# Ten score maxima moved into the value projection, and the fold's first stage regrouped

**Trace summary.** How to read it: one execution, slowest core, us unless ns; L and a number is a source line. 1 busy time by engine, 2 the same in 40 slices (tenths; PEclk the granted TensorE clock), 3 DMA queues, 4 the chain that set the end, 5 groups by cost and what they waited for, 6 DMA issues and landing times. The chain is left out here.

```text
span 1495.6 us, 22377 instructions
## 1 busy us (share of the span) xinstructions
PE 1448.1 (97%) x7681; PEld 1077.8 (72%) x7696; DVE 928.9 (62%) x1841; ACT 609.5 (41%) x1007; POOL 545.7 (36%) x455
## 2 busy tenths in 40 slices
PE   7999989999999999999999999999999999999887
PEld 5788768788888888888888785555555457777554
DVE  6887887855544554554243475766666468667664
ACT  5343455622431341243121114555556636442544
POOL 0333243302430441143152223444444576104773
PEclk9999999999999999999999998999999999999999
DMA  6111447503330431131445888677775464844337
GB/s 211 43 58 57 173 152 250 198 28 102 113 95 0 158 95 55 45 124 58 176 145 178 243 236 226 185 198 191 199 194 150 163 223 167 324 175 139 102 103 242
DMA packets 105226, 223.37 MB, mean 149 GB/s; under 512 B 9328, under 2 KB 35312, under 8 KB 104240
## 3 DMA queue, kind: packets, MB, share of 16 engines
q1 hardware_dynamic: 101392, 211.96, 44.3%
q0 software_dynamic: 3744, 10.23, 2.2%
HBM read 157.54 MB, written 64.36 MB: 148 GB/s over the span
## 5 line engine op out<-in xcount | busy, mean ns | idle before, releaser
L969 POOL TENSOR_TENSOR ff_w_lo<-ff_raw,ff_w_hi 128x1024 fp32r<-128x1024 f32 x64 | 153.5, 2399 | 219.6 <-ACT ff_w_hi L999 205.4
L115 PE MATMUL op_bank<-ff_x_hi,ff_w_lo 128*128 128x512 f32 x512 | 199.4, 390 | 0.0
L117 PE MATMUL op_bank<-ff_x_hi,ff_w_hi 128*128 128x512 f32 x512 | 199.4, 389 | 0.0
L116 PE MATMUL op_bank<-ff_x_lo,ff_w_hi 128*128 128x512 f32 x512 | 199.4, 389 | 0.0
L1239 DVE TENSOR_TENSOR ff_h_lo<-ff_hf,ff_h_hi 128x512 f32 (+1 forms) x64 | 146.3, 2286 | 53.7 <-ACT ff_h_hi L1127 53.4
L2075 ACT ACTIVATE at_pt<-at_st 128x512 f32<-128x512 f32 (+1 forms) x286 | 145.0, 581 | 71.5 <-PE at_st L2118 69.9
L1384 DVE CUSTOM_DVE_ANT_0 mx_mx<-mx_mx,mx_mask 128x128 f32<-128x128 f32 (+2 forms) x200 | 101.5, 517 | 40.6 <-PE mx_mx L1372 39.4
L999 ACT ACTIVATE ff_w_hi<-ff_raw 128x1024 fp32r<-128x1024 f32 x64 | 67.8, 1061 | 118.4 <-PE op_bank L117 115.9
L115 PEld LDWEIGHTS op_bank<-ff_x_hi,ff_w_lo 128*128 128x128 f32 x512 | 96.1, 188 | 20.2
L116 PEld LDWEIGHTS op_bank<-ff_x_lo,ff_w_hi 128*128 128x128 f32 x512 | 96.2, 188 | 20.0
L117 PEld LDWEIGHTS op_bank<-ff_x_hi,ff_w_hi 128*128 128x128 f32 x512 | 96.2, 188 | 19.9
(11 more groups left out here) (478 smaller groups left out, 3441.0 us busy)
## 6 DMA issues: line engine op xcount, KB each, us to landing
ff_raw<-in_Wug SPq DMA_DIRECT2D x64, 512.0 KB, 3.7
at_raw<-in_expert_gu SPq DMA_DIRECT2D x16, 704.0 KB, 7.7
mx_qp<-q_hi SPq DMA_DIRECT2D x12, 512.0 KB, 6.5
mx_kp<-k_hi SPq DMA_DIRECT2D x12, 512.0 KB, 10.9
at_raw<-in_expert_d SPq DMA_DIRECT2D x8, 768.0 KB, 9.6
expert_gu_bf<-at_cast SPq DMA_DIRECT2D x16, 352.0 KB, 5.7
ex_e_gu<-expert_gu_bf SPq DMA_DIRECT2D x8, 704.0 KB, 8.3
tm_ln_res<-in_x SPq DMA_DIRECT2D x4, 1024.0 KB, 5.4
```

Source lines behind the costliest of these rows:

```text
L115: pe.matmul(out, cut_l(ll), cut_r(rh), start=first, stop=False, **kw)
L116: pe.matmul(out, cut_l(lh), cut_r(rl), start=False, stop=False, **kw)
L117: return pe.matmul(out, cut_l(lh), cut_r(rh), start=False, stop=last, **kw)
L969: pool.tensor_tensor(w[j][1][:, :, :, :], raw[:, j], f32(w[j][0][:, :, :, :]), ALU.subtract)\
```

**Timings so far.**

| what | us |
|---|---|
| median of 3 runs | 1499.97 (1498.73 to 1501.67) |
| profiled execution, its time | 1497.31 |
| its span | 1495.6 |
| TensorE busy | 1448.1 (97%) |
| VectorE busy | 928.9 (62%) |
| ScalarE busy | 609.5 (41%) |
| GpSimd busy | 545.7 (36%) |
| start to start of 512-column matmuls in the projection | 0.23 |
| VectorE for one piece, 128 to 512 columns (with the accumulator's read where it masks) | 0.43 to 0.84 |
| one value tile without pieces on TensorE | 2.75 |

**Task.**

```python
x = fwht(x * SU_dp) / SCALE            # length-2048 Hadamard transform
x = x @ W_down.T * (Wscale_dp * SCALE)
...
qkv = x @ qkv_w.T + qkv_b
q, k = _rope(q), _rope(k)              # 16 heads of 32, 2 batches of 1024 tokens
scores = einsum('bhqd,bhkd->bhqk', q, k) / sqrt(D)
attn = softmax(where(causal, scores, -inf))
out = einsum('bhqk,bhkd->bqhd', attn, v)
```

**Change tried.** Pieces 0 to 9 of unit 1 (all in its first head, with 128, 256, 384, 512, 512, 128, 512, 256, 512 and 384 columns) are made in the last block's third and fourth value tiles, eight in the one and two in the other. Unit 0's attention then makes 38 pieces in its first ten steps, as the other units do. The fold's first stage is grouped as 2, 2, 3, 3, 3, 3 tiles instead of 3, 3, 3, 3, 3, 1, and the four stores of its result cover 4, 6, 3 and 3 tiles instead of 6, 6, 3 and 1.

```diff
     START = NCH // 2
-    GROUP, RING = 3, 5
-    GROUPS = -(-NCH // GROUP)
-    STORED = [6, 12, 15, NCH]
+    GROUPS, RING = (2, 2, 3, 3, 3, 3), 5
+    STORED = [4, 10, 13, NCH]
     STORE_AFTER = [5, 7, 9, 9]
...
-        return range(g * self.GROUP, min((g + 1) * self.GROUP, NCH)) if g >= 0 else range(0)
+        return range(sum(self.GROUPS[:g]), sum(self.GROUPS[:g + 1])) if g >= 0 else range(0)
...
+FRONT = 10
...
+    EARLY = {TURN + 1: (2, 2, 2, 2), TURN + 2: (2, 0, 0, 0)}
+
+    def early_at(i, n, k):
+
+        if i < NB - 1 or n not in EARLY:
+            return ()
+        first = sum(sum(EARLY[m]) for m in EARLY if m < n) + sum(EARLY[n][:k])
+        return range(first, first + EARLY[n][k])
...
                     if pieces:
                         mx.piece(pe, 0, 0, 0, pieces[k])
+                    for of in early_at(i, n, k):
+                        mx.piece(pe, 1, 1, 0, of)
...
+                for k in range(KT):
+                    for of in early_at(i, n, k):
+                        mx.top(dve, 1, of)
                 if i == NB - 1 and n == TURN:
                     mx.join(dve, 0)
                 dve.wait_ge(done, i * N + n + 1)
...
-                begin = FRONT if u else 0
-                count = NP - begin
-                lo, hi = (begin + count * sum(SHARES[:n]) // sum(SHARES) for n in (s, s + 1))
+                count = NP - FRONT
+                lo, hi = (FRONT + count * sum(SHARES[:n]) // sum(SHARES) for n in (s, s + 1))
```

More of the change, by code:

```diff
@@ L1457, in qkv @@
     ONES_AFTER = [KT, NQK - 1]
+    EARLY = {TURN + 1: (2, 2, 2, 2), TURN + 2: (2, 0, 0, 0)}
+    assert sum(map(sum, EARLY.values())) == FRONT and TURN + 2 == N - 1
+    def early_at(i, n, k):
[3 more added lines that the diff above has]
+        return range(first, first + EARLY[n][k])
     def stage(sp, i):
@@ L1876, in attend @@
     PAIR = 2
-    TURN_STEP, FRONT = 9, 10
+    TURN_STEP = 9
     SHARES = (4, 3, 4, 3, 4, 3, 4, 4, 5, 4)
```

**Effect.** The kernel needs nearly the same time, 0.37% less.

The kernel after the change took 1493.90 us (median of 4 runs, 1491.24 to 1494.22), the kernel before 1499.35 us in the same comparison (1497.55 to 1501.67): ratio 0.9963, 95% interval 0.9951 to 0.9976, faster by 5.5 us. That lies 0.9 us under the range that was given. In a second comparison (see the experiments) the same change took 1495.41 us against 1499.28, ratio 0.9973, interval 0.9959 to 0.9987.

What follows compares the result with a forecast made beforehand. TensorE, busy for 97% of the span, was taken to bound the kernel. Fold 2.4 us plus maxima 0.8 us made 3.2 us off 1499.97, so 1496.8 us, range 1494.8 to 1499.3.

Steps and rivals of the forecast that it cites:

- The fold: Fold's first stage: groups of 2 free TensorE's eviction waits of 2.40 and 1.05 us; net about 2.4 us gained.
- a second stage that comes late: End of the fold: the last group's rows are stored late, so 1 us comes back as a new wait.
- The maxima: Ten pieces moved from attention's unit 0 into the last two value tiles: net 0.8 us gained.
- ten pieces in the two value tiles: Last two value tiles: the pieces add 1.6 us, VectorE paces the tile with eight; charged 2.5 us.
- 2.0 us behind its first numerator copy: Attention's unit 0, first numerator copy to turn: 15.1 us against unit 1's 13.1, so 2.0 us gained.
- 1.3 us ahead of it: Attention's first four steps, mostly at a mean clock of 0.51: four pieces fewer save some 1.3 us.
- The counts of 30 and 24 pieces between copy and turn: Attention, first numerator copy to turn: unit 1 has 24 pieces instead of 30, the ground for unit 0's 2.0 us.
- the second stage's first low part: Fold's second stage: starts at 261.65 us, about 0.4 us ahead of use; let come only about 2.4 us sooner.
- the idle hand-over ahead of it, and so the half clock, stays: Hand-over to attention: TensorE's idle time and the half clock at attention's start remain, so no gain from them.
- the freed waits of the fold: Fold's first two groups: TensorE's waits for VectorE's evictions at the third tile go, 3.45 us in all.

**Why the prediction was wrong.**

I forecast 3.2 us off, 1496.8 us within 1494.8 to 1499.3; the first comparison gave 1493.9 us, 5.5 us off. The direction was right, the size was not.

**The main cause** is that the change lowers the time that TensorE spends at half clock; hardly any of its gain is work or waiting saved at the full clock. The granted clock is either 1.00 (2.4 GHz) or 0.50 (1.2 GHz), so the mean clock of a timed run tells how long it stood at the lower level. The kernel before stood there for 27 us on the mean of 63 runs, the whole change for 18.4 us in six runs timed against it again, and for 19.4 us in the first four. No run of the kernel before has a mean clock above 0.993, six of the ten runs of the change have. In the second comparison the change has 8.2 us less of half clock. About half of that is lost or won in time (6.8 us less of it shortened attention's first unit by 3.1 us), so 4.1 us, and the mean time fell by 3.8 us.

Each half of the change does a part of it. With the fold's regrouping alone the kernel took 1496.76 us, ratio 0.9982, 2.7 us off, with 5.1 us less of half clock. With the ten pieces moved alone it took 1497.78 us, ratio 0.9988, 1.7 us off, with 4.1 us less. Together the ratios make 0.9970, and the whole change timed twice gave 0.9963 (0.9951 to 0.9976) and 0.9973 (0.9959 to 0.9987). So the change is worth 4 to 4.5 us, and the rest of the first result's 5.5 us is within its scatter, since both intervals hold 0.9970. The second median, 1495.41 us, lies in the range; that it came so near is luck, as the prediction had no term for a change of the clock.

**The fold: right size, wrong ground.** The prediction freed two waits of TensorE for VectorE's evictions, 3.45 us, and took 1 us back for a second stage that comes late. That made 2.4 us, and the run with the regrouping alone gave 2.7 us. But most of the waiting was not freed. The releaser of the waits is VectorE in every trace, and they moved: the trace after has 1.23, 0.96 and 0.53 us ahead of later tiles and 0.59 us ahead of the second stage, 3.31 us against 3.45; the fold's regrouping alone left 2.7 and 0.3 us, against 3.8 us in before traced once more. What went is the one long wait. It lasts 3.2 us in the three traces with the old groups in which the clock had not fallen near 190 us, and in each of them the granted clock falls to 0.50 (1.2 GHz) within 0.7 us of its end, before or behind. From the fold's first tile to its second stage they took 59.9 to 61.3 us; the other two traces with the old groups, in which the clock fell near 190 us and not here, took 58.0 and 57.9, and the three with the new groups 57.9 to 58.9. The traces of 58.0 and 57.9 us start the stretch 1.0 us late, as the clock fell just ahead of it. From a matmul near 186 us, ahead of both places, the second stage starts 76.5 us later in those two, 77.4 to 78.8 us later in the other three with the old groups, and 75.4 to 76.4 us later with the new ones. So in this stretch the new groups are 0.1 to 1.1 us faster than the first two and 1 to 3.4 us faster than the three in which the clock fell at the long wait. That the shorter waits are what keeps the clock up is argued and not shown: filling the long wait of the old groups with 11 useless matmuls gave a ratio of 0.9995 (0.9983 to 1.0008) and 2.1 us less of half clock, which is within the noise, and its trace looks like the first of the unchanged kernel. I had read the granted clock only at attention's start.

The Trainium skill, page "TensorE: Matmul & The Clock Gate", Part 1, has the array's clock drop to 1.2 GHz after idle time, and the traces agree in all but one case: each stretch at 0.50 but the one near 1180 us with the pieces moved alone begins in an idle time of 1.0 to 3.3 us or within 1.8 us behind one. Of the warm-up at a kernel's start the page says that it is "run-variable"; so are the dips in the middle of this kernel, as two traces of the unchanged kernel have theirs in different places.

**The maxima: the price was fair, the clock was not.** I charged 2.5 us for ten pieces in the two value tiles; the hand-over from the projection to attention came 3.0 us later in each of the four traces with moved pieces. VectorE paces the tile with eight pieces, as forecast, and the loads of weights for the pieces wait 1.3 us for its reductions. I let unit 0 gain 2.0 us behind its first numerator copy and 1.3 us ahead of it, 3.3 in sum; at an unchanged half clock it gained 3.4 us. That nets 0.4 us in the traces against my 0.8. (Two readings of mine were off without much harm. The counts of 30 and 24 pieces between copy and turn, and of four ahead of the copy, fit neither the schedule nor the trace: the first four steps give up three pieces and the next six give up seven, 17 and 31 becoming 14 and 24, while VectorE starts 22 pieces between copy and turn in unit 0 and 17 in unit 1, five fewer on each side. And the second stage's first low part starts 0.8 us ahead of its use at 262.48 us, not 0.4.) Where the pieces are taken from made no difference that shows: with 17 of them left in the first four steps, as before, unit 0 took 32.5 us against 32.9, and the kernel 1497.85 us against 1497.78.

**The steps that failed** are two. The first is "the idle hand-over ahead of it, and so the half clock, stays". The wait did stay, 3.10 us before and after. The half clock behind it did not always: it lasted 13.6 us in all four traces without moved pieces, and 13.6, 13.6, 10.2 and 6.8 us in the four with them. Unit 0 then took 32.9, 32.5, 31.2 and 29.8 us, so each microsecond less of it gives back about half a microsecond. With it the stretch from unit 0's turn to unit 1's takes 45.2 us without moved pieces and 43.5 us on the mean of the four traces with them. The difference of 1.7 us is also what moving the pieces alone measured, but that kernel's own trace has only 0.4 us of it, so the match is no proof.

The second is that the freed waits of the fold were the gain. They were 3.45 us before and 3.31 us after, and what the regrouping alone took off was 5.1 us of half clock, worth 2.6 of the 2.7 us measured.

The page "TensorE: Matmul & The Clock Gate" of the Trainium skill, section "Terms", prices the lower level at the time spent there times one minus the ratio, here one half. The numbers above agree: 6.8 us less of it and 3.1 us less time in attention's first unit, 8.2 us less and 3.8 us less time in the whole kernel.

What stays open is where the half clock goes. The timed runs show that there is less of it with either half of the change, but they don't tell the place. Two of four traces don't decide whether the shorter half clock at attention's start belongs to the moved pieces, or to the whole change, or to the moment at which an execution meets it. The same holds for the dip near 853 us: the wait of 1.3 us ahead of it is in both traces of the first pair, but the clock fell in four of the five traces with the old groups and in none of the three with the new.

**What to carry to other kernels.**

Price a wait of TensorE by its length and by the clock behind it: here three waits of about 1 us came with less half clock than one of 3 us, though they sum to nearly the same. Before a change is judged by a pair of traces, take a second trace of the unchanged kernel; here two of them differed by 3 us in one stretch of the fold without any edit. And compare the mean granted clock of all timed runs: half of the half clock explained nearly all of the gain here, which no single pair of traces showed. Where TensorE waits for VectorE's evictions, regrouping its work moved most of the waiting and removed little, so ask which wait costs more than itself.

**What was not expected.**

- A wait of 1.0 to 1.3 us was followed by half clock in some executions and not in others: the clock fell near 190 us in two of eight traces and near 853 us in four, with the same code ahead of it at 190 us in all and waits of the same size.
- The dips near 190 us and 853 us last 3 to 4 us and the one near 212 us lasted about 3.4 us in two traces and 6.8 us in one, and the fold's stretch took 59.9 and 61.3 us with the short ones and 61.1 us with the long one, so its length doesn't follow the dip alone.
- Attention can start at the full clock behind an idle 3.1 us: in the second trace of the whole change the clock held 1.00 until 908 us, 1.7 us into it, and fell to 0.50 while TensorE was busy.
- With the pieces moved alone, one dip of 3.4 us began near 1180 us with TensorE busy for 3.7 of the 4 us before it and only one wait there, of 0.28 us.
